# Reordering the opening of a one-core decoder layer: context normalisation, weight split and value projections

### Which function is being tuned?

```python
def reference(x, ctx_1024, ...):            # x: 2 x 256 x 128, ctx_1024: 2 x 512 x 128, all float32
    x = layernorm(x + self_attn(x))          # 16 heads of 8, causal
    x = layernorm(x + xattn(ctx_1024, x))    # 16 heads of 64
    x = layernorm(x + ffn(x))                # grouped attention and 8 experts, top 1
def self_attn(x):
    q, k, v = heads(x @ W1 + b1)
    return merge(softmax(mask(q @ k.T / 8 ** 0.5)) @ v) @ Wp + bp
def xattn(ctx, lat):
    xn, ln = layer_norm(ctx, g1, b1), layer_norm(lat, g2, b2)
    k, v = split(concat([xn, ln], 1) @ Wkv)  # Wkv: 128 x 2048
    return merge(softmax(scale * (ln @ Wq) @ k.T) @ v) @ Wout
```

### What does the change do?

The first batch's context statistics come before VectorE's second query and key split, the second batch's after the first round of maxima. The normalisation of the context moves from GpSimd to ScalarE (`ctx_ln`, with a shift of minus mean times reciprocal deviation that VectorE computes in `ctx_shift`), and so does the full-precision copy of the transposed context (in `ctx_hi`) that VectorE made. Two copies of the query and key stacks move from VectorE to GpSimd (`sa_copies`). GpSimd splits the value weights after VectorE's last query and key split, and the key weights after the second context split. The value projection's chunks use banks 4, 6 and 7, later 5 too, instead of 4 to 7 in turn; the first eight wait for the first batch's context alone, and 0, 3, 3, 3, 3 and 4 of them now follow rounds 0 to 5 of the scores, where it was 0, 0, 3, 4, 4 and 5. The first batch's context is transposed after round 0, the second's after the fourth chunk; both were transposed after round 1. The loads of the key weights and of x move to SyncE's queue, and that of the value weights to ScalarE's.

```diff
@@ -247,6 +247,12 @@
         LCH = [("q", c) for c in (0, 2, 4, 6, 1, 3, 5, 7)] + [("v", 0), ("v", 2)] + [("k", c) for c in range(NP)] + [
             ("v", 4), ("v", 6)] + [("v", 2 * n + 1) for n in range(4)]
 
+        V_BANKS = [4, 6, 7, 4, 6, 7, 4, 6] + [5, 7, 4, 6] * 2
+
+        def v_bank_before(n):
+
+            return max((m for m in range(n) if V_BANKS[m] == V_BANKS[n]), default=None)
+
         block = ctx.enter_context(nc.Block())
 
 
@@ -256,7 +262,8 @@
         def _(sp):
             sp.dma_start(wA[:, :], d_a).then_inc(s_ldA, 16)
             sp.dma_start(cx[:, :], d_ctx).then_inc(s_ldc, 16)
-            sp.dma_start(wkv[:, 1024:2048], d_wkv[:, 1024:2048]).then_inc(s_ldv, 16)
+            sp.dma_start(wkv[:, 0:1024], d_wkv[:, 0:1024]).then_inc(s_ldk, 16)
+            sp.dma_start(xs[:, :], d_x).then_inc(s_ldx, 16)
             sp.dma_start(xq_w[:, :], d_wq).then_inc(s_ldq, 16)
             sp.dma_start(xout_w[:, :], d_wout).then_inc(s_ldo, 16)
             sp.wait_ge(s_S, NS)
@@ -301,13 +308,21 @@
                 pool.wait_ge(s_hi, 1)
                 pool.tensor_tensor(wkvl[:, w], wkv[:, w], wkvh[:, w].bitcast(F), ALU.subtract).then_inc(s_lo, 1)
 
+            def sa_copies(b):
+
+                m = slice(32 * b, 32 * b + 32)
+                sq = a1.qs[:, :].rearrange("p (n r d) -> p n r d", r=4, d=HD)
+                sk = a1.ks[:, :].rearrange("p (n r d) -> p n r d", r=4, d=HD)
+                pool.wait_ge(s_kev, 2 * b + 1)
+                pool.tensor_copy(sq[:, m, 2, :], sq[:, m, 0, :]).then_inc(s_po, 1)
+                pool.wait_ge(s_kev, 2 * b + 2)
+                pool.tensor_copy(sk[:, m, 1, :], sk[:, m, 0, :]).then_inc(s_po, 1)
+
+            sa_copies(0)
+            sa_copies(1)
+            pool.wait_ge(a1.s_ksplit, 2)
             kv_low(s_vhi, 1024, s_vlo)
-            mv = st[:, 0:32].rearrange("p (t c) -> p t c", c=2)
-            for b in range(B):
-                pool.wait_ge(s_crs, b + 1)
-                for t in range(4 * b, 4 * b + 4):
-                    pool.tensor_scalar(cx[:, P * t:P * t + P], cx[:, P * t:P * t + P], mv[:, t, 0:1],
-                                       st[:, 32 + t:33 + t], ALU.subtract, ALU.mult).then_inc(s_cln, 1)
+            pool.wait_ge(s_cTl, 2)
             kv_low(s_khi, 0, s_klo)
 
             rope = wG[:, G_ROPE:G_ROPE + 32].rearrange("p (t k d) -> p t k d", t=2, k=2)
@@ -373,7 +388,7 @@
                     max_slots(a2)
                 if s == 21:
                     pool.memset(a2.vp[:, :], 0.0).then_inc(s_po, 1)
-                    pool.wait_ge(s_po, 2)
+                    pool.wait_ge(s_po, 6)
                     pool.memset(a2.vp[:, :].rearrange("p (n c) -> p n c", c=32)[:, :, HD:HD + 1],
                                 1.0).then_inc(s_zero, 1)
                 if s in (26, 27):
@@ -422,8 +437,12 @@
             if b == 0:
                 pe.wait_ge(s_zero, 2 if a is a1 else 5)
             pe.wait_ge(a.s_qsplit, b + 1)
+            if a is a1:
+                pe.wait_ge(s_po, 2 * b + 2)
             q_transposes(pe, a, b, bq, a.s_T)
             pe.wait_ge(a.s_ksplit, b + 1 if a is a1 else 2 * b + 2)
+            if a is a1:
+                pe.wait_ge(s_po, 2 * b + 3)
             for g in range(kg):
                 for i in range(2):
                     pe.transpose(ps[:, bk + g // 2, 256 * (g % 2) + P * i:256 * (g % 2) + P * i + P],
@@ -688,23 +707,25 @@
                 t, half = n // 2, n % 2
                 if n == 0:
                     pe.wait_ge(s_vlo, 1)
-                    pe.wait_ge(s_cTl, 2)
                     pe.wait_ge(a1.s_k_ev, 2)
-                if n >= 4:
-                    pe.wait_ge(s_vev, n - 3)
+                if n % 8 == 0:
+                    pe.wait_ge(s_cTl, n // 8 + 1)
+                if v_bank_before(n) is not None:
+                    pe.wait_ge(s_vev, v_bank_before(n) + 1)
                 c = slice(1024 + 512 * half, 1536 + 512 * half)
                 tt = slice(P * t, P * t + P)
-                three(bank(4 + n % 4), cTh[:, tt], cTl[:, tt], wkvh[:, c], wkvl[:, c]).then_inc(s_vch, 1)
+                three(bank(V_BANKS[n]), cTh[:, tt], cTl[:, tt], wkvh[:, c], wkvl[:, c]).then_inc(s_vch, 1)
 
             vn = 0
-            for r, m in enumerate((0, 0, 3, 4, 4, 5)):
+            for r, m in enumerate((0, 3, 3, 3, 3, 4)):
                 pe_scores(pe, a1, r)
-                if r == 1:
+                if r == 0:
                     ctx_transposes(0)
-                    ctx_transposes(1)
-                for _ in range(m):
+                for k in range(m):
                     v_chunk(vn)
                     vn += 1
+                    if r == 2 and k == 0:
+                        ctx_transposes(1)
             pe.wait_ge(s_vev, 16)
             pe_maxrows(pe, a1, 0, 4)
             pe_maxrows(pe, a1, 1, 6)
@@ -1260,8 +1281,7 @@
                 act.wait_ge(s_ac, n_ac[0])
 
             act.dma_start(cols[:, :], d_cols).then_inc(s_ldc, 16)
-            act.dma_start(wkv[:, 0:1024], d_wkv[:, 0:1024]).then_inc(s_ldk, 16)
-            act.dma_start(xs[:, :], d_x).then_inc(s_ldx, 16)
+            act.dma_start(wkv[:, 1024:2048], d_wkv[:, 1024:2048]).then_inc(s_ldv, 16)
             A.preload_act_table_set("natural_log_exp_and_others")
 
             def rstd(out, var, scale, eps):
@@ -1286,7 +1306,7 @@
                 A.activation(ks[:, m, 0, :].bitcast(R), hv[:, m, 1, :], ACT.Copy).then_inc(s_kev, 1)
 
             def ctx_rstd(b):
-                act.wait_ge(s_cst, b + 1)
+                act.wait_ge(s_cst, 2 * b + 1)
                 rstd(st[:, 32 + 4 * b:36 + 4 * b], mv[:, 4 * b:4 * b + 4, 1], 1.0, e5).then_inc(s_crs, 1)
 
             def sa_qst(b):
@@ -1295,28 +1315,53 @@
                              ps[:, 4 * b:4 * b + 2, :].rearrange("p a (g t) -> p (a g) t", g=2),
                              ACT.Copy).then_inc(a1.s_q_ev, 1)
 
-            sa_hi(0)
-            act.wait_ge(s_ldv, 16)
-            A.activation(wkvh[:, 1024:2048], wkv[:, 1024:2048], ACT.Copy).then_inc(s_vhi, 1)
-            sa_hi(1)
-            sa_qst(0)
-            ctx_rstd(0)
-            ctx_rstd(1)
-            sa_qst(1)
-            for b in range(B):
+            def ctx_ln(b):
+                act.wait_ge(s_cst, 2 * b + 2)
+                for t in range(4 * b, 4 * b + 4):
+                    A.activation(cx[:, P * t:P * t + P], cx[:, P * t:P * t + P], ACT.Identity,
+                                 bias=st[:, 48 + t:49 + t], scale=st[:, 32 + t:33 + t]).then_inc(s_cln, 1)
+
+            def ctx_hi(b):
                 act.wait_ge(s_cT, b + 1)
                 A.activation(cTh[:, SC * b:SC * b + SC], bank(4 + b), ACT.Identity, bias=cols[:, C_B1:C_B1 + 1],
                              scale=cols[:, C_G1:C_G1 + 1]).then_inc(s_cTh, 1)
+                if b == 1:
+                    act.wait_ge(s_cTl, 1)
+                A.activation(cX[:, :], bank(4 + b), ACT.Identity, bias=cols[:, C_B1:C_B1 + 1],
+                             scale=cols[:, C_G1:C_G1 + 1]).then_inc(s_cTh, 1)
+
+            def v_out(n):
+                t, half = n // 2, n % 2
+                act.wait_ge(s_vch, n + 1)
+                A.activation(vc[:, 1024 * t + 512 * half:1024 * t + 512 * half + 512], bank(V_BANKS[n]),
+                             ACT.Copy).then_inc(s_vev, 1)
+
+            sa_hi(0)
+            sa_hi(1)
+            act.wait_ge(s_ldv, 16)
+            A.activation(wkvh[:, 1024:2048], wkv[:, 1024:2048], ACT.Copy).then_inc(s_vhi, 1)
+            ctx_rstd(0)
+            sa_qst(0)
+            sa_qst(1)
+            ctx_ln(0)
+            ctx_hi(0)
+            ctx_rstd(1)
+            for n in range(3):
+                v_out(n)
+            ctx_ln(1)
+            v_out(3)
+            ctx_hi(1)
+            for n in range(4, 8):
+                v_out(n)
             act.wait_ge(s_ldk, 16)
             A.activation(wkvh[:, 0:1024], wkv[:, 0:1024], ACT.Copy).then_inc(s_khi, 1)
+            for n in range(8, 12):
+                v_out(n)
             act.wait_ge(s_zero, 3)
             A.activation(a1.vp[:, :].rearrange("p (n c) -> p n c", c=32)[:, :, 0:HD], hv[:, :, 2, :],
                          ACT.Copy).then_inc(a1.s_vp, 1)
-            for n in range(16):
-                t, half = n // 2, n % 2
-                act.wait_ge(s_vch, n + 1)
-                A.activation(vc[:, 1024 * t + 512 * half:1024 * t + 512 * half + 512], bank(4 + n % 4),
-                             ACT.Copy).then_inc(s_vev, 1)
+            for n in range(12, 16):
+                v_out(n)
             act_maxrows(act, a1, 0, 4)
             act_maxrows(act, a1, 1, 6)
 
@@ -1699,16 +1744,18 @@
 
             def ctx_stats(b):
                 if b > 0:
-                    dve.wait_ge(s_cst, b)
+                    dve.wait_ge(s_cst, 2 * b)
                 stats(cx, range(4 * b, 4 * b + 4), s_cst, mv)
 
+            def ctx_shift(b):
+
+                dve.wait_ge(s_crs, b + 1)
```

(43 more changed lines are left out.)

### What did one profiled run look like?

How to read it: one execution, slowest core, us unless ns; L and a number is a source line. 1 busy time by engine, 2 the same in 40 slices (tenths; PEclk the granted TensorE clock), 3 DMA queues, 4 the chain that set the end, 5 groups by cost and what they waited for, 6 DMA issues and landing times.

```text
span 352.1 us, 7683 instructions
## 1 busy us (share of the span) xinstructions
PE 304.8 (87%) x3072; PEld 240.0 (68%) x3072; DVE 238.2 (68%) x439; ACT 193.5 (55%) x431; POOL 152.7 (43%) x142
## 2 busy tenths in 40 slices
PE   3776999998998999999999999875697779889882
PEld 2554767766677989898988888864465556666661
DVE  1886553579777898988588789448438563773746
ACT  1442558767756777787478889332721742244130
POOL 4352000000036899989767787078390034005200
PEclk9986999999999999999999999999969999977998
DMA  7300000000000000028000000000000000000000
GB/s 272 145 0 2 0 3 0 3 2 0 0 2 0 4 5 2 2 69 358 2 2 4 2 2 2 3 5 0 0 2 0 0 2 0 0 2 0 0 17 16
DMA packets 1923, 8.16 MB, mean 23 GB/s; under 512 B 344, under 2 KB 600, under 8 KB 1632
## 3 DMA queue, kind: packets, MB, share of 16 engines
q1 hardware_dynamic: 1456, 6.88, 5.1%
q10 hardware_dynamic: 432, 0.79, 0.7%
HBM read 7.41 MB, written 0.26 MB: 22 GB/s over the span
## 4 chain that ended last, share of the span: by engine, by line
PE 67%; DVE 15%; ACT 9%; issue 4%; DMA 2%; POOL 2%; POOLq 1%; SPq 0%; DVEq 0%; ACTq 0%
PE ps L974 12%; PE ps L870 9%; PE ps L857 6%; DVE stats L618 4%; PE ps L859 4%; PE ps L660 3%; PE ps L563 3%; PE ps L1162 3%; ACT ga_pt L596 3%; PE ps L662 3%; PE ps L661 3%; DMA wkv_raw<-d_wkv 2%; PE ps L1116 2%; PE ps L415 2%; PE ps L994 2%
## 5 line engine op out<-in xcount | busy, mean ns | idle before, releaser
L342 POOL TENSOR_TENSOR probs<-probs,rc 128x768 f32<-128x768 f32 x62 | 89.6, 1467 | 93.8 <-DVE rc L1896 93.6
L1881 DVE TENSOR_REDUCE negmax<-ps 128x1 f32<-128x768 f32 x64 | 59.0, 954 | 17.0 <-PE ps L859 16.7
L1417 ACT ACTIVATE probs<-ps,negmax 128x768 f32<-128x768 f32 x64 | 57.2, 898 | 19.8 <-DVE negmax L1881 19.6
L870 PE MATMUL ps<-ident,probs 64*128 64x64 f32 x768 | 58.7, 225 | 0.9 <-DVE probsT L1890 0.9
L870 PEld LDWEIGHTS ps<-ident,probs 64*128 64x128 f32 x768 | 53.0, 138 | 3.7 <-issue 1.3
L1890 DVE COPY probsT<-ps 128x512 f32<-128x512 f32 x56 | 36.2, 681 | 3.8 <-PE ps L870 3.8
L396 POOL TENSOR_TENSOR xm_lo<-mask_rows,h2T_lo 128x512 fp32r<-128x512 f32 x8 | 14.0, 1756 | 50.6 <-ACT mask_rows L1563 50.6
L974 PE MATMUL ps<-probsT,vc 128*64 128x128 f32 x512 | 35.0, 279 | 0.5 <-ACT ot L1449 0.5
L618 DVE TENSOR_REDUCE stats<-ps 128x4 f32<-128x1024 f32 (+1 forms) x24 | 28.2, 1217 | 10.6 <-PE ps L460 8.4
L857 PE MATMUL ps<-kc_hi,q_hi 64*128 64x512 f32 x64 | 31.2, 488 | 1.3 <-ACT probs L1417 1.3
L974 PEld LDWEIGHTS ps<-probsT,vc 128*64 128x64 f32 x512 | 27.3, 136 | 5.5 <-issue 1.4
(11 more groups left out here) (275 smaller groups left out, 760.0 us busy)
## 6 DMA issues: line engine op xcount, KB each, us to landing
w_raw<-d_we SPq DMA_DIRECT2D x1, 2048.0 KB, 9.0
w_raw<-d_we SPq DMA_DIRECT2D x1, 1024.0 KB, 11.0
wA<-d_a SPq DMA_DIRECT2D x1, 768.0 KB, 4.5
wG<-d_g SPq DMA_DIRECT2D x1, 556.0 KB, 11.8
wkv_raw<-d_wkv ACTq DMA_DIRECT2D x1, 512.0 KB, 7.6
ctx_tok<-d_ctx SPq DMA_DIRECT2D x1, 512.0 KB, 7.0
wkv_raw<-d_wkv SPq DMA_DIRECT2D x1, 512.0 KB, 8.7
xq_w<-d_wq SPq DMA_DIRECT2D x1, 512.0 KB, 9.6
```

Source lines behind the costliest of these rows:

```text
L342: pool.tensor_tensor(p, p, rc[:, k:k + 1].to_broadcast([P, KT * P]), ALU.mult).then_inc(s_done, 1)
L870: return pe.transpose(out, pr[rows, (slot * KT + kt) * P:(slot * KT + kt + 1) * P], ident[rows, rows])
L1417: A.activation(pr[:, slot * 768:slot * 768 + 768], ps[:, 2 * u:2 * u + 2, :].rearrange("p a b -> p (a b)")[:, 0:768], ACT.Exp, bias=negmax ...
L1881: V.tensor_reduce(negmax[:, k:k + 1], ps[:, 2 * u:2 * u + 2, :].rearrange("p a b -> p (a b)")[:, 0:768], X, ALU.max, negate=True).then_inc ...
```

### How fast was the old version?

| what | value |
|---|---|
| median of three runs | 353.95 us |
| profiled execution | 354.14 us, span 352.1 us |
| TensorE busy | 304.8 us, 87% of the span |
| VectorE busy | 238.2 us, 68% |
| ScalarE busy | 193.5 us, 55% |
| GpSimd busy | 152.7 us, 43% |
| mean granted TensorE clock | 0.957 |
| chain that ended last | TensorE 67%, VectorE 15%, ScalarE 9%, issue 4% |

### What happened to the run time?

The edit saved 2.7% of the run time.

The changed kernel takes 344.24 us (median of four, 343.43 to 344.55), against 353.73 us before: ratio 0.9729, 95% interval 0.9706 to 0.9751.

What follows compares the result with a forecast made beforehand. The prediction took the opening's value chunks and row maxima, then one TensorE-led chain, to bound the kernel. The sixteenth chunk's evacuation at 41.5 instead of 48.21 us gave 6.7 us, 6.0 kept: 347.9 us, between 345.9 and 351.0.

Steps and rivals of the forecast that it cites:

- The path: Opening: first maxima from about 17.4 us, first chunk about 21.6, last evacuation near 41.5, last maxima split near 40.9 us.
- The term taken off for the slow rate and for ScalarE: Opening: 6.0 of 6.7 us kept, for longer 0.43 us matmuls and ScalarE's context normalisation and second copy between evacuations.
- GpSimd's place: Opening: GpSimd's 2.36 us weight subtraction slowed VectorE's 2.25 us query split; it now goes after VectorE's splits.
- the standstill before the first chunk: Before the first chunk at 29.75 us: TensorE idle 3.34 us because the second batch's context must be normalised, transposed, split.
- what follows is one chain led by TensorE, which carries it to the end: Behind the opening: one TensorE-led chain carries the opening's 6.7 us gain to the kernel's end.
- The feared way: Opening: gaps hold TensorE at 0.43 us a matmul; evacuated near 50.5 us, kernel about 356.2 us; chance of slower 0.06.

### Why was the prediction wrong in size?

The main cause of the measured gain is that eight of the sixteen value chunks no longer wait for the second batch's context, and that the first batch's context is ready early enough to use this. The first chunk starts at 20.80 us instead of 29.75 us, and the opening ends at 40.59 us instead of 48.21 us. With the wait for both batches put back into the changed kernel, the opening ended at 47.29 us and the kernel took 350.04 us, so 6.70 of the 7.62 us were gone. Put alone into the kernel before, the wait for one batch gave 2.62 us; and with the first context transposed and split one round later, the changed kernel's opening ended 2.4 to 2.8 us later. So neither does it alone.

- **The path was named rightly.** The forecast put the first chunk near 21.6 us (measured 20.80 us), the last evacuation near 41.5 us (40.59 us) and the last split of the maxima near 40.9 us (39.88 us). It was about 0.9 us too late throughout, mainly because the first maxima began at 16.68 us and not near 17.4 us. From the first chunk to the last evacuation it had laid out 19.9 us, and the trace shows 19.79 us; that agreement is in part luck, as two chunks ran at the slow rate where three or four had been put in, and in a second profile with three slow chunks the same stretch took 20.30 us.
- **The term taken off for the slow rate and for ScalarE was wrong.** Adding up the new order gave 6.7 us of gain, and 6.0 us were kept, because matmuls at 0.43 us might last for more chunks and ScalarE has more to do between evacuations. The opening gave 7.62 us. The profile after shows the granted clock at 0.52 from 20.8 to 23.7 us and at 1.00 from 23.7 us on: six matmuls at 1.2 GHz, after which TensorE ran at 2.4 GHz. TensorE had stood still for 0.79 us ahead of the first chunk. Before, it had stood still for 3.34 us there, and the clock was 0.50 from 29.8 to 33.0 us and 0.60 from 33.0 to 36.0 us. ScalarE's second normalisation held TensorE for 0.42 us once, ahead of the second batch's transposes. The Trainium skill (TensorE: Matmul & The Clock Gate, section "What's actually happening") says that the point of the rise differs from one run of a kernel to another. The traces agree: in a second profile of the same kernel the seventh to ninth matmuls still took 0.43 us, and the opening ended 0.43 us later.
- **GpSimd's place was half right.** The forecast said that VectorE would be freed by GpSimd's subtraction standing behind its splits. The second query split did fall from 2.25 us to 0.55 us. But the 2.39 us subtraction now held VectorE's next instruction on two inputs, the shift of four columns, which took 1.44 us, and VectorE's second copy of the key stacks waited behind it. With the subtraction put back ahead of the second split, the shift took 0.15 us, the split 1.11 us, and the opening ended 0.8 to 1.2 us later, where TensorE's transposes also waited 1.10 us for GpSimd's copies of the stacks. The Trainium skill (SBUF — State Buffer, section "Who interferes with whom") says that a VectorE instruction with two SBUF inputs contends with a GpSimd instruction that reads SBUF, and that the port pair they share is an exclusive lock. The trace agrees: the held shift ends 0.02 us after GpSimd's subtraction does (15.62 and 15.60 us).
- **Part of the standstill before the first chunk was overlooked.** The forecast put the 3.34 us down to the second batch's context alone. But VectorE's split of that context took 1.84 us, where the first batch's took 0.69 us, beside GpSimd's 2.34 us subtraction of the key weights, which ended at 29.10 us. In the changed kernel that subtraction stands behind the split, which takes 0.69 us. So about 1.15 us of the standstill seem to be GpSimd's; no run moved this subtraction alone. The timeline of VectorE and then that of GpSimd, kernel before:

```profile
26.16 0.69 DVE L1712 TENSOR_TENSOR ctxT_lo<-ctxT_f,ctxT_hi 128x512 fp32r<-128x512 f32 x1
...
27.81 1.84 DVE L1712 TENSOR_TENSOR ctxT_lo<-ctxT_f,ctxT_hi 128x512 fp32r<-128x512 f32 x1
```

```profile
26.76 2.34 POOL L302 TENSOR_TENSOR wkv_lo<-wkv_raw,wkv_hi 128x1024 fp32r<-128x1024 f32 x1 [3.87 <-ACT wkv_hi L1311]
```

- **The step that failed: "what follows is one chain led by TensorE, which carries it to the end".** It held for 172 us: the last exponential of the cross-attention came 7.58 us earlier, at 212.54 us instead of 220.12 us. It did not hold for the last stage, whose profiled length was 132.0 us before and 130.1 us after with the same instructions. What differs is the granted clock, 0.93 and 0.95, and with it the time in which TensorE's 658 matmuls were under way, 103.3 and 100.5 us. In seven other profiles with the same last stage the length was 128.5 to 129.1 us in six, with the matmuls under way for 98.1 to 99.8 us at a clock of 0.95 to 0.98, and 131.3 us in one, with 102.0 us at 0.94. VectorE and ScalarE were busy there for the same time to 0.4 us, so the length goes with TensorE's rate. One of the short ones (128.7 us) is the kernel before with nothing changed but the first wait and the banks, so a short last stage does not need the new order. A shift of the start was taken as a shift of the end, and the range had no room for a last stage that comes out some 2 us longer or shorter; without these 1.9 us the time would have been about 346.1 us, inside the range.
- **The feared way did not happen.** The rival was that gaps between chunks hold TensorE at 1.2 GHz to the end of the opening, and that the kernel takes 356.2 us. From the first chunk to the sixteenth TensorE stood still once, for 0.42 us, and from 23.7 us on the clock stayed at 1.00.

The miss of 3.7 us (347.9 to 344.24 us) is made up of 1.6 us by which the opening gained more than was kept, 1.9 us of the last stage, and 0.2 us by which the kernel before was faster in the comparison than in its first three runs (353.73 and 353.95 us).

What is not settled is how much of the gain behind the opening belongs to the change. Two comparisons gave 9.5 and 9.7 us, both above the 7.6 and 7.2 us of the opening in their profiles. In the second, the fastest executions of the two kernels lie 7.85 us apart (351.19 and 343.34 us), so the rest seems to lie in how often an execution meets a low clock in its last stage; why the changed kernel should meet it less often is not shown. A run with the changed kernel held back, so that its last stage began 1.2 us later than before, took 353.19 us against 353.01 us (ratio 1.0020, 0.9986 to 1.0054), which fits either reading, as its ten executions fell into two groups some 2.5 us apart.

### What carries over to other kernels?

When a stage waits for two halves of its input, look for how much of its work needs the first half alone, and then pull that half's preparation ahead of everything that does not feed it: here the wait alone gave 2.6 us and the order alone 0.9 us, but both together 7.6 us. Forecast the moved stage and what follows it as two terms: the middle of the kernel carried the gain to 0.04 us, while a last stage with many short waits took 128.5 to 132.0 us in nine profiles, as the granted clock fell. And when an instruction is moved out of one engine's way, ask whom it stands beside now.

### What was not expected of the hardware?

- The last stage's clock falls at different places in executions of one kernel: profiled lengths of 128.9 us (mean granted clock 0.98) and 130.1 us (0.95) for the same program. With TensorE held back ahead of the middle, five executions of one program took 352.2 to 352.4 us at a mean clock of 0.972 to 0.974, and five took 354.0 to 355.3 us at 0.958.
- Idling TensorE costs twice: after 7.56 us without work the sixteen transposes that follow took 3.36 us at a clock of 0.56, against 1.97 us in the profile after.
- A VectorE cast lasted through a whole series of GpSimd memsets, not only one; that they held it is read from the times and was not tested. In the kernel after, VectorE's cast of the identity starts at 2.25 us and takes 2.72 us, where the same cast took 0.22 us before. GpSimd's three memsets run back to back from 2.16 to 4.88 us, and the cast ends at 4.97 us. It cost nothing, as VectorE's next work came at 7.08 us. The timeline of VectorE and then that of GpSimd, kernel after:

```profile
2.25 2.72 DVE L1783 CAST const_r<-ident 128x128 fp32r<-128x128 f32 x1 [2.25 <-POOL const_f L299]
```

```profile
2.16 0.52 POOL L288 MEMSET sa_qs<- 128x512 f32 x1
2.62 0.52 POOL L289 MEMSET sa_ks<- 128x512 f32 x1
3.08 1.80 POOL L302 MEMSET sa_vpad<- 128x2048 f32 x1
```
